# An eight-core vision and sequence block: turned tokens of distance attention staged in DRAM, and VectorE's statistics placed later

### What is the reference?

```python
def _L2_attn_ref(inputs, rotation_params, entangle_params, Wq, Wk, Wv):
    Q = einsum('bsd,ed->bse', einsum('bsd,de->bse', inputs, rot), Wq)
    K = einsum('bsd,ed->bse', einsum('bsd,de->bse', inputs, ent), Wk)
    V = einsum('bsd,ed->bse', inputs, Wv)
    dist2 = sum(Q * Q)[:, :, None] + sum(K * K)[:, None, :] - 2.0 * einsum('bqd,bkd->bqk', Q, K)
    scores = exp(-dist2)
    return einsum('bqk,bkd->bqd', softmax(scores, axis=-1), V)

t = t + _L2_attn_ref(_ln_t(t), ...)          # for all 32 images: the norm after it takes statistics over the batch
```

### Which lines change?

Three things. The 16 transfers from `tr` straight to `xt` become two stores of `tr` into a scratch tensor in DRAM (2 x 64 channels x 1024 tokens, one slot for each parity of `m`) and one load that brings it back twice, to both halves of the partitions. VectorE may overwrite a slot of `tr` as soon as the two stores have landed, and TensorE waits for the one load. In the last pair of the Fourier part VectorE first copies the spectra and the folded weights and then takes the statistics of image 0, and it turns image 0 ahead of the four `hidden` steps instead of behind them.

```diff
--- before.py
+++ after.py
@@ -819,15 +819,16 @@
                 norm_scaled(q - 1)
             if not c:
                 images_done(dve)
-                later["first_statistics"]()
                 later["fold_weights"]()
             mixed(q)
             if not c:
                 later["fold_products"]()
+                later["first_statistics"]()
             turned(q)
             if not c:
                 later["second_statistics"]()
                 later["fuse_weights"]()
+                later["first_transposed"]()
             if f:
                 scores(q + 2)
             if c:
@@ -841,7 +842,6 @@
             hidden(q, 1, 0)
             hidden(q, 1, 1)
             if not c:
-                later["first_transposed"]()
                 later["first_products"]()
             if f:
                 mixture(q + 2)
@@ -899,7 +899,6 @@
     QT = T // 4
     CV = C + 1
     SLOTS = 4
-    TURNS = 16
     MOM_AT = HT - C
     def sem(name):
         return sems.new(f"b_{name}")
@@ -957,6 +956,7 @@
     x2_loaded = [sem(f"x2_loaded{k}") for k in range(SLOTS)]
     t3_stored = [sem(f"t3_stored{h}") for h in range(2)]
     res_loaded = [sem(f"res_loaded{h}") for h in range(2)]
+    tr_stored = [sem(f"tr_stored{h}") for h in range(2)]
     xt_loaded = [sem(f"xt_loaded{h}") for h in range(2)]
     ahead_loaded = sem("ahead_loaded")
     dve_chain = sem("dve_chain")
@@ -1005,15 +1005,16 @@
 
         def turn(m):
 
+            place = d["turned"][m % 2]
             sp.wait_ge(S["turned"], m + 1)
             if m >= 2:
+                sp.wait_ge(xt_loaded[m % 2], 16 * (m // 2))
+            for b in range(2):
+                sp.dma_start(place[b * SIDE:(b + 1) * SIDE].rearrange("i (a x) -> a i x", a=4), tr[:, m % 2, b]).then_inc(tr_stored[m % 2], 16)
+            if m >= 2:
                 sp.wait_ge(S["s"], (m - 1) * KB)
-            for a in range(4):
-                for b in range(2):
-                    for copy in range(2):
-                        at = copy * C + b * SIDE
-                        sp.dma_start(xt[at:at + SIDE, m % 2, a * QT:(a + 1) * QT], tr[a * SIDE:(a + 1) * SIDE, m % 2, b])\
-                            .then_inc(xt_loaded[m % 2], 16)
+            sp.wait_ge(tr_stored[m % 2], 32 * (m // 2 + 1))
+            sp.dma_start(xt[:, m % 2], place.unsqueeze(0).broadcast_to([2, C, T])).then_inc(xt_loaded[m % 2], 16)
 
         def first_loads():
             load(0)
@@ -1151,7 +1152,7 @@
 
         def norm_products(m):
 
-            pe.wait_ge(xt_loaded[m % 2], 16 * TURNS * (m // 2 + 1))
+            pe.wait_ge(xt_loaded[m % 2], 16 * (m // 2 + 1))
             if m >= 2:
                 pe.wait_ge(S["t3"], m - 1)
             elif m == 0:
@@ -1344,7 +1345,7 @@
         def turned(m):
             dve.wait_ge(S["xn0"], m + 1)
             if m >= 2:
-                dve.wait_ge(xt_loaded[m % 2], 16 * TURNS * (m // 2))
+                dve.wait_ge(tr_stored[m % 2], 32 * (m // 2))
             dve.transpose(tr[:, m % 2].rearrange("p b (t n) -> p b n t", n=NT), xn[:, m % 3].rearrange("p n (b c) -> p b n c", b=2)).then_inc(S["turned"], 1)
 
         def products(m):
@@ -2716,7 +2717,7 @@
 def program(nc, d):
 
     d = dict(d, out=d["out"].rearrange("b y x c -> b (y x) c"))
-    scratch = {"x1": ([2, 2, P, NT * C], F32), "x2": ([ALL, P, NT * C], F32), "t3": ([OWN, T, C], F32),
+    scratch = {"x1": ([2, 2, P, NT * C], F32), "x2": ([ALL, P, NT * C], F32), "t3": ([OWN, T, C], F32), "turned": ([2, C, T], F32),
                "bounce": ([2, 2, 3, C, T], BF16), "bounce_max": ([2, 3 * 4 * NT, P], BF16)}
     for n, (s, dt) in scratch.items():
         d[n] = nc.dram_tensor(f"{n}_scratch", s, dt, kind="Internal").ap()
```

### What did one profiled run look like?

How to read it: one execution, slowest core, us unless ns; L and a number is a source line. 1 busy time by engine, 2 the same in 40 slices (tenths; PEclk the granted TensorE clock), 3 DMA queues, 4 the chain that set the end, 5 groups by cost and what they waited for, 6 DMA issues and landing times. The chain is left out here.

```text
span 1767.9 us, 50124 instructions; the slowest of 8 cores (1755.3 to 1767.9 us)
## 1 busy us (share of the span) xinstructions
PE 1545.0 (87%) x21404; PEld 906.3 (51%) x21404; DVE 1000.3 (57%) x2846; ACT 948.3 (54%) x1300; POOL 523.7 (30%) x400
## 2 busy tenths in 40 slices
PE   3899999999999587898889898899875889987998
PEld 1666666666666333443444343444363245545997
DVE  5576677677674444555456555555433867524544
ACT  1243443343343286787777788778732056644553
POOL 1135434534534433334445333433201001000000
PEclk9899999999999798999999999999976589988999
DMA  6442343334222022223342222211003333000001
GB/s 176 101 114 81 83 108 94 85 96 110 73 61 79 25 56 53 68 57 76 86 132 53 50 56 53 63 49 46 17 1 73 49 56 56 2 1 12 4 4 26
DMA packets 141226, 109.93 MB, mean 62 GB/s; under 512 B 98236, under 2 KB 116924, under 8 KB 139452
## 3 DMA queue, kind: packets, MB, share of 16 engines
q1 hardware_dynamic: 141000, 106.68, 24.3%
HBM read 67.72 MB, written 22.12 MB: 51 GB/s over the span
## 5 line engine op out<-in xcount | busy, mean ns | idle before, releaser
L1289 ACT ACTIVATE b_e<-b_scores,b_k 128x1024 f32<-128x1024 f32 x256 | 272.6, 1111 | 150.5 <-PE b_scores L1186 121.6
L1186 PE MATMUL b_scores<-b_y,b_xt 64*64 64x512 f32 x2048 | 270.1, 646 | 1.9 <-DVE b_y L1360 1.5
L1297 ACT ACTIVATE b_e<-b_e 128x1024 f32<-128x1024 f32 x256 | 256.0, 1054 | 0.0
L1199 PE MATMUL b_attn<-b_e,b_xn 64*64 64x512 f32 x2048 | 242.9, 589 | 0.0
L1071 POOL TENSOR_TENSOR b_sc<-b_sc,b_minus_half 128x8 f32<-128x8 f32 x64 | 105.3, 1645 | 408.0 <-DVE b_sc L1338 408.0
L1186 PEld LDWEIGHTS b_scores<-b_y,b_xt 64*64 64x64 f32 x2048 | 102.8, 201 | 97.5 <-issue 70.9
L1199 PEld LDWEIGHTS b_attn<-b_e,b_xn 64*64 64x64 f32 x2048 | 77.4, 133 | 123.1 <-issue 103.4
L2272 DVE TENSOR_REDUCE c_top<-c_rows 128x1 f32<-128x512 f32 (+3 forms) x192 | 102.1, 554 | 49.7 <-PE c_rows L1927 31.3
L2168 ACT ACTIVATE c_p<-c_keys 128x512 f32<-128x512 f32 (+3 forms) x192 | 89.8, 491 | 69.8 <-PE c_keys L1946 44.4
L1162 PE MATMUL b_work<-b_xt,b_w_z 64*64 64x256 f32 x512 | 44.4, 472 | 87.0 <-DMA b_xt<-b_tr 87.0
L1352 DVE TENSOR_TENSOR b_prod<-b_work,b_xt 128x1024 f32<-128x1024 f32 x32 | 39.2, 1224 | 119.0 <-PE b_work L1162 119.0
(11 more groups left out here) (326 smaller groups left out, 3052.1 us busy)
## 6 DMA issues: line engine op xcount, KB each, us to landing
a_land<-x_cf_dram SPq DMA_DIRECT2D x32, 512.0 KB, 7.9
x_scratch<-a_x1w SPq DMA_DIRECT2D x64, 256.0 KB, 2.0
b_xt<-b_tr SPq DMA_DIRECT2D x512, 32.0 KB, 1.9
a_xr<-x_half_dram SPq DMA_DIRECT2D x16, 512.0 KB, 9.3
a_xh<-x_scratch SPq DMA_DIRECT2D x128, 64.0 KB, 2.5
b_x2in<-x_scratch SPq DMA_DIRECT2D x32, 256.0 KB, 3.0
b_x2res<-x_scratch SPq DMA_DIRECT2D x32, 256.0 KB, 3.5
r_m_in<-stu_m_dram SPq DMA_DIRECT2D x4, 1024.0 KB, 5.3
```

The source lines that it names most:

```text
L1186: t = pe.matmul(scores[cols, kb % 2, h * HT:(h + 1) * HT], by_tile(rows, m)[:, kb, cols], y[rows, m % 2, :], start=True, stop=True)
L1199: t = pe.matmul(attn[cols, a, :], xn[rows, m % 3, kb, :], e2[rows, kb % 4, h * HT:(h + 1) * HT], start=(kb == 0), stop=(kb == KB - 1))
L1289: act.activation(e1[:, kb % 4], scores[:, kb % 2], ACT.Exp, bias=k2[:, m % 2, kb:kb + 1]).then_inc(S["e1"], 1)
L1297: act.activation(e2[:, kb % 4], e1[:, kb % 4], ACT.Exp).then_inc(S["e2"], 1)
```

### What were the times without the change?

| what | before |
|---|---|
| median of 3 runs | 1776.06 us |
| the three runs | 1771.5, 1776.06, 1862.51 us |
| the profiled execution, its own time | 1769.69 us |
| its span (slowest core) | 1767.9 us |
| busy over the span: PE, DVE, ACT, POOL | 87%, 57%, 54%, 30% |
| granted TensorE clock, mean of each core | 0.935 to 0.940 |
| first product and last score matmul of distance attention | start at 606.8 and 1267.1 us |
| transfers `tr` to `xt` | 512 of 32 KB |

### What was predicted before the run?

A loop of latencies was taken to set the pace: 70 us counted over 31 images, perhaps 7 in the first, a few of slow clock, together about 78 off 1776, giving 1698 us, range 1668 to 1738.

### What happened to the run time?

Slower: a run takes 11.9% more time than it did.

The changed kernel takes 1982.66 us (median of 4), the kernel before 1774.16 us: a ratio of 1.119, 95% interval 1.115 to 1.122. It is slower by 208.5 us, outside the predicted range and on the other side. A ratio leaves out the runs in a slower state of the chip, as the 1862.51 us among the four of the kernel before, and so differs a little from the quotient of the medians.

The account below looks back on a forecast made before the run.

Parts of the forecast that it names:

- That the wait for the turned tokens lies on the path: TensorE stands still once per image until turned tokens land, 87.0 us in all, and no other engine covers it.
- That ten microseconds of issuing are what makes the transfer long, and that three issues end that: Turned tokens' transfer: sixteen issues take 10.17 us; afterwards two store issues and one load issue, about 0.6 us each.
- That the load takes 4.3 us, as another 512 KB load did: Load from DRAM scratch to `xt`: 4.3 us, the last term of a path of some 8 us.
- That the stores land in 2.0 us, as a 256 KB store did: Stores of turned tokens into DRAM scratch: land in about 2.0 us, after two issues of 1.3 us together.
- That a slow clock would be shed: TensorE behind the longest waits: a few microseconds of slow clock would go too.
- The strongest way to the other side: Two dependent DRAM trips exceed 12 us; wait stays or grows a microsecond per image, near 1790 us; slower overall had 0.04.
- That VectorE's new order hardly counts: VectorE's reordering moves about 3 us of statistics and hardly counts in the kernel's time.
- That with a quick transfer GpSimd's tokens leave about a microsecond of slack, and some images still wait a little: GpSimd's tokens come no sooner by themselves; the shorter period leaves about a microsecond of slack, so some images still wait.

### Why was the prediction wrong?

Forecast was 1698 us, faster by 78; measured are 1982.66 us, slower by 208.5 (ratio 1.119). The main cause: the new load is one transfer whose access pattern begins with a count of 2 (the two copies), and it runs on two of the 16 DMA engines, at 53 GB/s and a DMA share of 0.13. From its issue to TensorE's start it took 12.3 to 15.1 us per image (median 13.4), on a path that TensorE waits for, where 4.9 us had been forecast for its issue and landing. With the same bytes moved by two loads of 64 rows the kernel took 1722.06 us, 260.6 us less.

- **That the wait for the turned tokens lies on the path.** Right. TensorE stood idle for it 87.0 us before; when it grew to 258.7 us the kernel followed, and when it shrank to 8.5 us, in the variant with one store of 128 rows and four loads of 32 rows, the kernel took 1681.69 us.
- **That ten microseconds of issuing are what makes the transfer long, and that three issues end that.** Right about the issues: they shrank from 10.17 us for sixteen to 1.12 us for two stores and 0.54 us for the load. But the sixteen small transfers, each of 32 rows, had also been short: each landed in 1.9 us.
- **That the load takes 4.3 us, as another 512 KB load did. This is the step that failed.** It took a median of 13.4 us with its issue, and 12.6 us in the first image, where no other load was on its way. The row chosen to price it had the same bytes and another shape, and the shape decided. With the two copies stored in DRAM 8 rows apart, so that nothing was read twice and the count stayed 2, the kernel took 2089.79 us and the load ran at the same 53 GB/s. With the 8 rows removed, so that the load was one even step of 128 rows, the kernel took 1754.54 us, and the load ran at 291 GB/s and landed in 3.6 us. With four groups of 32 rows the share was 0.26 and the rate 90 to 96 GB/s.
- **That the stores land in 2.0 us, as a 256 KB store did.** Mis-sized in the same way. Their outermost count is 4, the DMA share 0.27, and the load could be issued only 4.9 us after the first store issue, against a forecast of 3.3. With one store of 128 rows, at a share of 0.98, it was 2.1 us. In all the path was 18.3 us in the median (17.1 to 20.0) against a forecast of 8, and about 12 before.
- **That a slow clock would be shed.** It was gained instead. Idle for 9.36 us in the image looked at, TensorE was granted 0.50 of its clock, the lower level, and sixteen score matmuls took 3.64 us instead of 1.96. The sixteen norm products right behind the wait took 1.98 or 1.99 us in all 32 images, as they had in only 6 before; at the full clock they take 1.09. TensorE's busy time rose by 40.3 us, and with 171.7 us of waiting that closes the 214.1 us between the two spans to 2.1 us.
- **The strongest way to the other side, two trips of over 12 us because eight cores load at once, near 1790 us.** The place was right and the reason was not. The eight cores load just as many bytes in the kernel with two loads, at 257 to 279 GB/s. The size, a microsecond per image, was off: the wait grew by 5.4 us per image (171.7 over 32).
- **That VectorE's new order hardly counts.** Right: alone it gave a ratio of 0.996 (0.991 to 1.001). The first image's wait fell from 9.6 to 5.2 us in it, too little to show in the kernel's time.
- **That with a quick transfer GpSimd's tokens leave about a microsecond of slack, and some images still wait a little.** Borne out in one variant. With one store of 128 rows and four loads of 32 rows the path took about 7.4 us in the image looked at, near the forecast 8. VectorE then waited 65.2 us for GpSimd's tokens, and TensorE still waited in 8 images, 8.5 us in all. That kernel took 1681.69 us, 5.1% less than before (ratio 0.949). So the idea was worth about what was forecast; the access patterns written for it were not what the forecast had priced.

### What carries over to other kernels?

Price a DMA by its access pattern and not by its bytes: read the outermost count on both sides of every `dma_start`, and take as a yardstick only a transfer with the same one. A leading broadcast or a leading `a` from a `rearrange` is a reason to split the transfer or to change the layout in DRAM, even at the price of more issues; a DMA share that stands at 2/16 or 4/16 while everything waits gives it away. And a wait on TensorE's path costs more than its own length when the granted clock falls in it.

### What did the runs show of the hardware?

- A count of 2 gave a DMA share of 0.13 and 53 GB/s, and a count of 4 a share of 0.26 to 0.27 and 90 to 96 GB/s. Loads of 64 or 128 rows gave 0.83 to 0.88 and 279 to 291 GB/s by themselves, in their fullest microsecond, and 0.93 to 1.05 and 257 to 298 GB/s with neighbours. It did not matter whether the count of 2 was a repeated read or two groups of different rows.
- The count of 2 stood on the source side of a load, the count of 4 on the source side of a load and on the destination side of a store.
- An estimate from the 53 GB/s: one engine moves about 26 GB/s in rows of 4 KB (53 over 2), so 256 KB on one engine is some 10 us.
- A transfer on few engines delays its neighbours: 256 KB loads landed in 9.8 and 10.2 us when issued behind the load on two engines, in 3.4 and 4.4 us behind the two loads on all engines, and in 3.0 and 3.5 us in the kernel before. In one image the share stayed at 0.12 to 0.13 for another 4 us after the load had landed (1022 to 1026 us). That the neighbours' parts stood in line on those two engines is inferred from this.
- In the same image TensorE was idle for 9.36 us. The granted clock was 1.00 up to the start of the wait, 0.50 in its last 4 us, and still 0.50 for the first matmuls behind it.
